# An attention stage in another order, with the even- and odd-headed queries made by ScalarE

## The chip, the cores and the metric

One core of a Trainium2 chip runs the whole program. The metric is the device time of one execution in microseconds (us): 1606.84 us, the median of three runs (1604.77 to 1612.58).

## What is computed

Eight batches of 1024 rows of 256 numbers pass through one adaptive-norm block: a linear attention with 16 heads of 16, then a feed-forward with one shared and 32 routed experts, each row going to the one with the largest gate logit. Cut to what matters:

```python
mod = silu(c) @ wmod                       # six vectors of 256 for each batch
h = layernorm(x) * (1 + ca) + sa
q, k, v = split(h @ W_qkv.T)               # 16 heads of 16
q = (elu(q) + 1) * scale;  k = elu(k) + 1
# causal linear attention, state S = sum of k v^T, Z = sum of k
num = tril(q k^T) v + q S
den = max(rowsum(tril(q k^T)) + q Z, 1e-6)
x = x + ga * (num / den) @ W_out.T         # ga kept away from 0
h2 = layernorm(x) * (1 + cb) + sb
x = x + gb * (shared(h2) + sigmoid(top) * routed(...))   # expert = argmax(h2 @ gate_w)
```

## The kernel before

`build` calls `attention`, then the routing and the two expert stages. The change touches `attention` alone. There each engine runs its own written order of work, tied to the others by semaphores: `wait(engine, name, value)` holds an engine's queue until another has counted that far. No scheduler moves anything. `batches` (L357) runs `body` for batch 0 and 1 written out, then in a loop whose body holds two batches, then once more for what is left over. A body goes through 8 tiles of 128 rows (`i`, here "tile 0" to "tile 7"); q, k and v are made for pairs of tiles, one pair ahead. At each tile PE does this, in order:

- `scores` (L431 on) for tile i into PSUM `pS4`, with the pair's k and the queries in an even- and an odd-headed copy, the other heads' rows being zero (`q_even_odd`)
- even tiles: `x_transpose` of the next pair into `pQ`; odd tiles: `k_rows`, the transpose of k
- `project` of tile i-2: o times the output weights, gated by the batch (`wo_hi`, `wo_lo`), into `pO`. All large products are three products of a leading and a remaining part (`mm3`, L85 to L87)
- odd tiles: the k product of the next pair
- `sums` of tile i-1: state times q, masked scores times v, and the new state; on even tiles with `denominators` (L459) in the middle of it
- tiles 3 to 6: `h2_transpose` of a pair of rows of the batch before
- even tiles: the q product of the next pair, then `spread_denominators` (L468), which turns the widened reciprocals into `pS4`; odd tiles: the v product
- tiles 3 to 6: `logits` of the gate

ScalarE (ACT) empties most of PSUM: `modulate`, the copy of the scores to `A` (L629), `elu_parts` (exp and relu: ek, rk or eq, rq), `v_rows` (L609), `den_wide` (L644), `den_all` (L649), `krow`, and from SBUF the norms (`norm` L572, `norm2` L582) and `o_hi` (L619). VectorE (DVE) does the mask of the first quarter of the scores, `h_lo`, `o_lo`, the residual and its statistics, `kT` and `qT`, the running sums of k (`k_sums`, L762: a copy of the carry and two scans), the state, `invert` (two small operations) and `o`. GpSimd (POOL) makes `q_even_odd` (`spread_q`, L672), masks the other three quarters of the scores (L695), `qz`, and the second layer's `h2s` and `h` with their DMA; on tile 0 also the gated output weights. There are two buffers of `wo_hi` and `wo_lo`, so that the next batch's can be made on tile 0 while the last two tiles of the batch before are still to be projected. The reciprocal root of the second norm is 12 small operations in a chain on DVE and one more, at tile 2 ahead of the mask.

Of the kernel before, what the change touches and what calls it, by code (L numbers as in the profile page):

```python
# [35 lines left out]
X = 32  # L36
# [102 lines left out]
def attention(nc, scope, g):  # L139
# [13 lines left out]
    wo_hi, wo_lo = [sb(f"wo_hi{n}", [P, EC, E], F32R) for n in range(2)], [sb(f"wo_lo{n}", [P, EC, E], F32R) for n in range(2)]  # L153
# [162 lines left out]
    stat2 = sb("stat2", [P, 6])  # L316
    mean2, shift2, rstd2 = sb("mean2", [P, TB, 2]), sb("shift2", [P, TB]), sb("rstd2", [P, TB])
# [6 lines left out]
    def ps(name, shape):  # L324
# [11 lines left out]
             "newton2 xn2_done lg_out sc_selected k_done_el q_el h2_scaled h2_done "  # L336
# [32 lines left out]
    with nc.Block() as block:  # L369
        @block.sync  # L370
        def _(sp):
            zero = X1[:, NT:NT + 4, :]

            def body(b, first, last, slot):
# [20 lines left out]
        def _(pe):  # L395
# [49 lines left out]
            def project(b, i, free, wo):  # L445
                wait(pe, "wo_ready", b + 1 if i >= 0 else b)
                wait(pe, "olo", tiles(b, i))
                wait(pe, *free)
                for c in range(EC):
                    mm = mm3(pe, pO[:, 0:E], (o_hi[i % 2][:, c, :], o_lo[i % 2][:, c, :]),  # L450
                             (wo_hi[wo][:, c, :], wo_lo[wo][:, c, :]), c == 0, c == EC - 1)
                mm.then_inc(s["pr_done"], 1)

            def denominators(b, p, start=False):
                wait(pe, "qz_done", pairs(b, p))
                wait(pe, "den_ok", pairs(b, p - 1))
                for t in range(2):
                    for c in range(EC):
                        mm = pe.matmul(pN[:, 1, 0, t * H + c * HC:t * H + (c + 1) * HC], qz[p % 2][:, c, t * P:t * P + P], blocks[:, :, 0],  # L459
                                       start=start and t == 0 and c == 0, stop=True, skip_group_check=True)  # L460
                mm.then_inc(s["den_done"], 1)

            def spread_denominators(b, p):
                wait(pe, "den_widened", pairs(b, p))
                wait(pe, "sc_masked", tiles(b, 2 * p))
# [6 lines left out]
            def sums(b, i, next_pair=None):  # L472
# [7 lines left out]
                if next_pair is not None:  # L480
                    denominators(*next_pair)
# [35 lines left out]
            def body(b, first, last, slot):  # L517
                for i in range(TB):
# [8 lines left out]
                    if not behind(2):  # L527
                        normed = 3 <= i - 1 < 3 + PB and not first
                        project(b, i - 2, ("lg_out", pairs(b - 1, i - 4)) if normed else ("x1_done", tiles(b, i - 3)),
                                slot if i >= 2 else 1 - slot)  # L530
                    if i % 2 and not last:
                        qk(b, p + 1, E, "k_done", ("krow_out", pairs(b, p)))
                    if not behind(1):
                        sums(b, i - 1, (b, p) if i % 2 == 0 and not last else None)
                    elif i == 0 and not last:
                        denominators(b, 0, start=True)
                    if 3 <= i < 3 + PB and not first:
                        u = i - 3
# [11 lines left out]
                    if 3 <= i < 3 + PB and not first:  # L550
                        logits(b - 1, i - 3)
# [11 lines left out]
        def _(act):  # L563
# [40 lines left out]

            def v_rows(b, p, i):
# [6 lines left out]
            def body(b, first, last, slot):  # L612
                for i in range(TB):
# [6 lines left out]
                    if not last:  # L620
# [9 lines left out]
                        if i == 0:  # L630
                            wait(act, "wo_scaled", b + 1)
                            wait(act, "pr_done", tiles(b - 2, TB - 1))
                            act.activation(wo_hi[slot][:, :, :], wo_gated[:, :, :], ACT.Copy).then_inc(s["wo_led"], 1)
                        if i % 2:
                            elu_parts(b, p + 1, "k_done", ek, rk, ("k_done_el", pairs(b, p)), "k_parts")
                    if 3 <= i < 3 + PB and not first:
                        wait(act, "ht_done", pairs(b - 1, i - 3))
                        wait(act, "lg_done", pairs(b - 1, i - 4))
                        act.activation(h2T[:, :, :, :].rearrange("p t c l -> p (t c l)"), pO[:, :], ACT.Copy).then_inc(s["h2T_out"], 1)
                    if not last:  # L640
                        if i % 2 == 0:
# [4 lines left out]
                            elu_parts(b, p + 1, "q_done", eq, rq, ("q_el", pairs(b, p)), "q_parts")  # L646
# [6 lines left out]
                    if 2 <= i < 2 + PB and not first:  # L653
                        norm2(b - 1, i - 2)
# [6 lines left out]
            v_rows(0, 0, None)  # L661
            batches(act, body)

        @block.gpsimd
        def _(pool):
            def spread_q(b, p, last_use):

                wait(pool, "q_el", pairs(b, p))
                wait(pool, "sc_done", last_use)
                apart(pool, noted, b)  # L670
                for h in range(2):
                    ins = pool.tensor_scalar(q_even_odd[p % 2][:, :, h, :], qT[p % 2][:, :, :], parity[:, h:h + 1], None, ALU.mult)  # L672
                ins.then_inc(s["q_spread"], 1)

# [5 lines left out]
            def body(b, first, last, slot):  # L680
                for i in range(TB):
                    p = i // 2
                    if not last:
# [6 lines left out]
                        if i % 2:  # L690
                            spread_q(b, p + 1, tiles(b, i - 2))
# [5 lines left out]
                        if i == 0:  # L697
                            wait(pool, "wo_led", b + 1)
                            wait(pool, "pr_done", tiles(b - 2, TB - 1))
                            apart(pool, noted, b)  # L700
                            pool.tensor_tensor(wo_lo[slot][:, :, :], wo_gated[:, :, :], wo_hi[slot][:, :, :], ALU.subtract).then_inc(s["wo_ready"], 1)
                        if i % 2:
                            q_times_sums(b, p + 1)
                    if 2 <= i < 2 + PB and not first:
                        u = i - 2
# [21 lines left out]
            spread_q(0, 0, 0)  # L727
# [6 lines left out]
        def _(dve):  # L734
# [30 lines left out]
            def invert(b, p):  # L765
                wait(dve, "den_done", pairs(b, p))
                dve.tensor_scalar(den[:, :, :], pN[:, 1, 0, 0:2 * H].rearrange("p (t h) -> p t h", t=2), DEN_MIN, None, ALU.max).then_inc(s["den_ok"], 1)
# [4 lines left out]
            def body(b, first, last, slot):  # L772
                for i in range(TB):
# [5 lines left out]
                    if i == 2 and not first:  # L779
                        wait(dve, "mv2", tiles(b - 1, TB - 1))  # L780
                        wait(dve, "xn2_done", pairs(b - 2, PB - 1, 2))
# [849 lines left out]
```

## Time and profile before

| what | value |
|---|---|
| median of three runs | 1606.84 us |
| the profiled execution | 1613.77 us, span 1612.2 us |
| busy over the span | PE 84%, DVE 47%, ACT 40%, POOL 52% |
| attention, first scores to the last batch's end | 41.9 to 703.6 us |
| PE, mean granted clock of the execution | 0.917 |

Starts are counted from the span's start. A busy PE is not PE at its peak, since matmuls overlap and their ends are modelled. The granted clock is a share of 2.4 GHz; the records know two levels, 1.00 and 0.5 (1.2 GHz). A wait is named by what ended it: `<- DVE o_lo` means that PE stood until o_lo was counted; "issue" means that the profile shows nothing that it waited for.

### The profile page before, as it was taken

To read this page: it belongs to the slowest core of one execution; us is meant where nothing else is said; L and a number is where in the kernel's file an instruction comes from. 1 tells how busy PE (TensorE), PEld (TensorE's weight loads), DVE (VectorE), ACT (ScalarE), POOL (GpSimd) and SP (SyncE) were. 2 spreads that over 40 slices of the span, in tenths; PEclk is the share of its full clock that TensorE was granted. 3 is DMA by queue.
4 is the path that set the end of the run, shared out by engine and by line. 5 is a ranking of instruction groups with operands and counts; after the bars stand their busy time and mean duration, and the time that the engine had idled before them with its cause. 6 is when DMAs were issued, how large, how long until landed. Compare 5 with 4: busy or idle time off the path is not lost. (4 is left out here: it accounts for less than half of the span.)

```text
span 1612.2 us, 31674 instructions
## 1 busy us (share of the span) xinstructions
PE 1357.6 (84%) x10036; PEld 1150.1 (71%) x10037; DVE 758.4 (47%) x1467; ACT 645.9 (40%) x1149; POOL 837.2 (52%) x632
## 2 busy tenths in 40 slices
PE   4888888988898888852798959988999889978997
PEld 2767767777787777751577848877878778757886
DVE  3676666565656565645577622211212112114666
ACT  2464555565656555632232213322323223222332
POOL 2444546474647465643036766456654654605664
PEclk8798898999899989975799979999999999998998
DMA  6600200101010201002224443444443444413543
GB/s 202 211 2 8 79 2 24 64 33 57 21 67 22 68 21 67 21 27 78 79 85 160 156 166 125 169 143 132 167 166 123 166 157 143 157 44 110 164 138 108
DMA packets 94678, 158.42 MB, mean 98 GB/s; under 512 B 7512, under 2 KB 72536, under 8 KB 94304
## 3 DMA queue, kind: packets, MB, share of 16 engines
q1 hardware_dynamic: 59872, 99.70, 18.4%
q0 software_dynamic: 11008, 33.57, 6.4%
q10 hardware_dynamic: 23680, 23.60, 4.5%
q8 instruction: 72, 1.18, 0.3%
q14 instruction: 46, 0.38, 0.1%
HBM read 103.85 MB, written 52.99 MB: 97 GB/s over the span
## 5 line engine op out<-in xcount | busy, mean ns | idle before, releaser
L1459 POOL TENSOR_TENSOR w_hi<-raw,nought 128x1024 fp32r<-128x1024 f32 x64 | 121.2, 1894 | 184.7 <-DMA raw<-in_rw 172.0
L1596 DVE TENSOR_TENSOR r_prod<-r_U,r_act_g 128x512 f32<-128x512 f32 x84 | 58.1, 692 | 271.5 <-ACT r_act_g L1558 264.1
L1515 PE MATMUL r_D<-w_down,aT 128*128 x672 | 159.2, 380 | 1.6 <-ACT r_ys L1572 1.6
L672 POOL TENSOR_SCALAR q_even_odd<-qT,parity 128x512 f32<-128x512 f32 x66 | 106.5, 1624 | 93.8 <-DVE qT L752 93.2
L1461 POOL TENSOR_TENSOR w_lo<-raw,w_hi 128x1024 fp32r<-128x1024 f32 x64 | 151.8, 2371 | 5.0
L1558 ACT ACTIVATE r_act_g<-r_G 128x512 f32<-128x512 f32 x84 | 50.2, 597 | 252.2 <-PE r_U L87 252.2
L695 POOL TENSOR_SCALAR_AFFINE_SELECT A<-A 128x1536 f32<-128x1536 f32 x64 | 101.1, 1580 | 83.1 <-ACT A L629 82.9
L1515 PEld LDWEIGHTS r_D<-w_down,aT 128*128 128x128 f32 x672 | 121.2, 190 | 15.2 <-issue 2.2
L1074 POOL DMA_INDIRECT slot_rows<-s_to_scale,s_where x64 | 71.8, 1122 | 86.3 <-DVE s_where L1225 68.4
L85 PE MATMUL r_G<-w_hi,x_lo 128*128 x168 | 77.0, 459 | 36.9 <-POOL w_lo L1461 30.7
L441 PE MATMUL pS<-q_even_odd,kT 32*128 32x256 f32 x1024 | 76.0, 411 | 29.2 <-ACT den_all L649 22.5
L1590 DVE TENSOR_TENSOR x_lo<-r_X,x_hi 128x256 fp32r<-128x256 f32 x84 | 35.7, 425 | 129.4 <-ACT x_hi L1549 129.3
L629 ACT ACTIVATE A<-pS 128x1536 f32<-128x1536 f32 x64 | 92.3, 1442 | 0.0
L1108 POOL DMA_INDIRECT s_got<-slot_results,s_where x64 | 69.0, 1078 | 43.5 <-POOL s_where L1105 43.5
L1170 ACT ACTIVATE s_act_g<-s_pG 128x512 f32<-128x512 f32 x64 | 38.3, 599 | 132.4 <-PE s_pU L87 132.4
L85 PE MATMUL pQ<-h_hi,wq_lo 128*128 128x256 f32 x264 | 82.9, 314 | 9.2 <-DVE h_lo L738 6.3
L85 PE MATMUL pO<-wo_hi,o_lo 128*128 128x256 f32 x128 | 44.4, 347 | 51.2 <-DVE o_lo L778 29.6
L85 PE MATMUL s_pY<-sw_hi,s_a_lo 128*128 128x256 f32 x256 | 74.9, 293 | 14.8 <-DVE s_gated L1211 11.3
L711 POOL TENSOR_TENSOR h2s<-xn,sc 128x512 f32<-128x512 f32 x32 | 41.5, 1298 | 78.6 <-ACT xn L582 78.6
L86 PE MATMUL pQ<-h_lo,wq_hi 128*128 128x256 f32 x264 | 78.5, 297 | 0.0
L490 PE MATMUL pN<-A,v_pad 128*32 128x128 f32 x2048 | 78.3, 300 | 0.0
L87 PE MATMUL pQ<-h_hi,wq_hi 128*128 128x256 f32 x264 | 78.2, 296 | 0.0
(214 smaller groups left out, 3975.1 us busy)
## 6 DMA issues: line engine op xcount, KB each, us to landing
raw<-in_rw SPq DMA_DIRECT2D x64, 512.0 KB, 5.4
w_down<-in_rw SPq DMA_DIRECT2D x32, 512.0 KB, 3.7
slot_rows<-X SPq DMA_DIRECT2D x24, 512.0 KB, 5.7
r_rows<-slot_rows ACTq DMA_DIRECT2D x44, 256.0 KB, 2.9
slot_results<-r_ys ACTq DMA_DIRECT2D x42, 256.0 KB, 2.9
X<-in_x SPq DMA_DIRECT2D x8, 1024.0 KB, 12.5
h_rows<-h POOLq DMA_DIRECT2D x32, 256.0 KB, 2.6
s_rows<-h_rows SPq DMA_DIRECT2D x16, 512.0 KB, 4.5
```

What stands on the lines that cost most here:

```text
L85: pe.matmul(out, lhs[1], rhs[0], start=start, stop=False, **kw)
L86: pe.matmul(out, lhs[0], rhs[1], start=False, stop=False, **kw)
L87: return pe.matmul(out, lhs[0], rhs[0], start=False, stop=stop, **kw)
L441: mm = pe.matmul(pS4[:, j, c * 2 * P:(c + 1) * 2 * P].rearrange("p (h l) -> p h l", h=2), kT[p % 2][r, c, l], q_even_odd[p % 2][r, c, :, l ...
L490: mm = pe.matmul(pN[32 * j:32 * j + 32, 0, c, :], v32, A[i % 2][:, j, c * 2 + eo, :], start=i % TB == 0 and c == 0 and eo == 0, stop=True, ...
L629: act.activation(A[i % 2][:, 1:4, :, :].rearrange("p n h l -> p n (h l)"), pS4[:, 1:4, :], ACT.Copy).then_inc(s["sc_copied"], 1)
L672: ins = pool.tensor_scalar(q_even_odd[p % 2][:, :, h, :], qT[p % 2][:, :, :], parity[:, h:h + 1], None, ALU.mult)
L695: pool.affine_select(out=a, in_=a, compare_op=ALU.is_ge, fill=0.0, base=0, pattern=[[0, 12], [1, P]], channel_multiplier=-1).then_inc(s["s ...
L1074: pool.indirect_dma_start(out=xs_d, out_offset=bass.IndirectOffsetOnAxis(ap=where[n][:, t:t + 1], axis=0), in_=to_scale[n][:, t, :], in_of ...
L1459: pool.tensor_tensor(w_hi[:, k, w], raw[k][:, w], nought[:, :].broadcast_to([P, W3]), ALU.add).then_inc(w_lead, 1)
L1461: pool.tensor_tensor(w_lo[:, k, w], raw[k][:, w], w_hi[:, k, w], ALU.subtract).then_inc(w_ready, 1)
L1515: mm = pe.matmul(pD[:, 0:E], aT[k % 2][:, j, :], w_down[:, bass.ds(slot, 1), j * E:(j + 1) * E].rearrange("p a w -> p (a w)"), start=j == ...
```

## The change

- The loop of `batches` holds one batch, and the output weights have one buffer: `wo_hi` (ACT) and `wo_lo` (POOL) are made on tile 1, behind the last projection of the batch before.
- `denominators` leaves the middle of `sums`, goes ahead of it and writes to `pS4` in place of `pN`. `spread_denominators` goes ahead of the q product, `invert` behind `split` on DVE, and `den_all` ahead of `eq` and `rq` on ACT.
- DVE makes `o` ahead of the state and the running sums of k; the chain of the reciprocal root moves from the head of tile 2 to its end, reading a copy of the means (`mean2_kept`).
- `h2_transpose`, its evacuation and `logits` move from tiles 3 to 6 to tiles 4 to 7, `norm2` and POOL's part of it from 2 to 5 to 3 to 6.
- `spread_q` moves from POOL to ACT, as a copy with a scale by partition, on odd tiles behind `norm`, which itself moves ahead of `v_rows`.

Its core:

```diff
     def batches(eng, body):
-        body(0, True, False, 0)
-        body(1, False, False, 1)
-        with eng.Fori(1, B // 2) as m:
-            for k in range(2):
-                body(m * 2 + k, False, False, k)
-        body(B, False, True, 0)
+        body(0, True, False)
+        body(1, False, False)
+        with eng.Fori(2, B) as b:
+            body(b, False, False)
+        body(B, False, True)
...
-            def denominators(b, p, start=False):
+            def denominators(b, p):
                 wait(pe, "qz_done", pairs(b, p))
-                wait(pe, "den_ok", pairs(b, p - 1))
+                wait(pe, "sc_masked", tiles(b, 2 * p))
...
                     if i % 2 and not last:
                         qk(b, p + 1, E, "k_done", ("krow_out", pairs(b, p)))
+                    if i % 2 == 0 and not last:
+                        denominators(b, p)
                     if not behind(1):
-                        sums(b, i - 1, (b, p) if i % 2 == 0 and not last else None)
...
+                        sums(b, i - 1)
...
                         if i % 2 == 0:
+                            spread_denominators(b, p)
                             qk(b, p + 1, 0, "q_done", ("h32_done", pairs(b, p + 1)))
-                            spread_denominators(b, p)
...
+            def spread_q(b, p, last_use):
+
+                wait(act, "q_el", pairs(b, p))
+                wait(act, "sc_done", last_use)
+                for h in range(2):
+                    ins = act.activation(q_even_odd[p % 2][:, :, h, :], qT[p % 2][:, :, :], ACT.Copy, scale=parity[:, h:h + 1])
+                ins.then_inc(s["q_spread"], 1)
...
                         if i % 2:
                             elu_parts(b, p + 1, "k_done", ek, rk, ("k_done_el", pairs(b, p)), "k_parts")
...
+                            norm(b, p + 2)
+                            spread_q(b, p + 1, tiles(b, i - 2))
+                        else:
                             wait(act, "den_inv", pairs(b, p))
...
                             act.activation(den_all[p % 2][:, :, :, :].rearrange("p t c l -> p (t c l)"), pS4[:, 0, :], ACT.Copy).then_inc(s["den_out"], 1)
+                            elu_parts(b, p + 1, "q_done", eq, rq, ("q_el", pairs(b, p)), "q_parts")
                         else:
                             v_rows(b, p + 1, i)
-                            norm(b, p + 2)
...
-                for h in range(2):
-                    ins = pool.tensor_scalar(q_even_odd[p % 2][:, :, h, :], qT[p % 2][:, :, :], parity[:, h:h + 1], None, ALU.mult)
...
                         if i % 2 == 0:
                             split(b, p + 1)
+                            invert(b, p)
...
                         k_sum(b, p + 1, i)
-                        sum_k(b, p + 1)
                     if not behind(1):
                         j = i - 1
+                        wait(dve, "num_done", tiles(b, j))
+                        wait(dve, "den_out", pairs(b, j // 2))
...
+                    if i % 2 and not last:
+                        sum_k(b, p + 1)
+                    if i == 2 and not first:
+                        wait(dve, "mean2_kept", b)
```

Three places show how the written orders move. First PE, on an even tile without h2, from `sums` on; before (each `L85` begins the q product, twelve matmuls of which three stand here):

```order
L479 MATMUL pN<-qT,S 128x128 x2
L459 MATMUL pN<-blocks,qz 128x8 x4
L490 MATMUL pN<-A,v_pad 32x128 x16
L497 MATMUL pSt<-v_pad,krow 128x128 x2
L85 MATMUL pQ<-h_hi,wq_lo 128x256
L86 MATMUL pQ<-h_lo,wq_hi 128x256
L87 MATMUL pQ<-h_hi,wq_hi 128x256
```

and now:

```order
L461 MATMUL pS<-blocks,qz 128x8 x4
L480 MATMUL pN<-qT,S 128x128 x2
L489 MATMUL pN<-A,v_pad 32x128 x16
L496 MATMUL pSt<-v_pad,krow 128x128 x2
L469 MATMUL pS<-ident,den_wide 128x128 x4
L85 MATMUL pQ<-h_hi,wq_lo 128x256
```

The transposes of `den_wide` stood behind all twelve and stand ahead of them now; the denominators went ahead of the sums.

Second ACT, on tile 3 of the first batch with its next even tile; `xn` is the norm of the next pair, `h` the modulation on the even tile. Before:

```order
L624 ACTIVATE krow<-pQ 128x512
L629 ACTIVATE A<-pS 128x1536
L602 ACTIVATE ek<-pQ 128x512
L603 ACTIVATE rk<-pQ 128x512
L609 ACTIVATE v_pad<-pQ 128x16x2x16
L572 ACTIVATE xn<-X,shift,rstd 128x256 x2
L619 ACTIVATE o_hi<-o 128x256
L591 ACTIVATE h<-pQ,shiftT,scaleT 128x256 x2
```

and now:

```order
L629 ACTIVATE krow<-pQ 128x512
L634 ACTIVATE A<-pS 128x1536
L599 ACTIVATE ek<-pQ 128x512
L600 ACTIVATE rk<-pQ 128x512
L569 ACTIVATE xn<-X,shift,rstd 128x256 x2
L607 ACTIVATE q_even_odd<-qT,parity 128x2x256 x2
L614 ACTIVATE v_pad<-pQ 128x16x2x16
L624 ACTIVATE o_hi<-o 128x256
```

Norm and copies of the queries come between `rk` and the value rows, and `o_hi` behind all of them.

Third DVE, on the same odd tile from `kT` on (the `BN` rows are the statistics of later batches, in batches 0 and 1 alone). Before:

```order
L744 SCALAR_TENSOR_TENSOR kT<-ek,rk 128x512
L759 COPY k_carry<-k_sums 128x2
L762 SCALAR_TENSOR_TENSOR k_sums<-kT,k_carry,zero_row 128x256 x2
L809 TENSOR_TENSOR S<-pSt,blocks 128x256
L816 TENSOR_TENSOR o<-pN,den_all 128x256
L175 BN_STATS stats<-X 128x6 x3
L178 BN_AGGR mean<-stats 128x2 x3
L778 TENSOR_TENSOR o_lo<-o,o_hi 128x256
```

and now:

```order
L743 SCALAR_TENSOR_TENSOR kT<-ek,rk 128x512
L808 TENSOR_TENSOR o<-pN,den_all 128x256
L810 TENSOR_TENSOR S<-pSt,blocks 128x256
L758 COPY k_carry<-k_sums 128x2
L761 SCALAR_TENSOR_TENSOR k_sums<-kT,k_carry,zero_row 128x256 x2
L175 BN_STATS stats<-X 128x6 x3
L178 BN_AGGR mean<-stats 128x2 x3
L777 TENSOR_TENSOR o_lo<-o,o_hi 128x256
```

`o` comes right behind `kT`, the running sums behind the state.

## Rows read from the trace of the kernel before

**Rows 1.** Busy time by batch: stretch, us, PE, PEld, DVE, ACT, POOL, granted clock, DMA.
```profile
41.90:115.07 73.17, 62.63 (x666) 52.91 (x665) 46.99 (x146) 40.23 (x65) 32.12 (x23) 0.89 0.32 109
115.07:208.00 92.93, 75.69 (x777) 66.78 (x780) 63.86 (x168) 48.62 (x82) 47.71 (x35) 0.87 0.12 38
208.00:297.41 89.41, 75.34 (x761) 66.12 (x753) 54.12 (x123) 47.40 (x81) 45.86 (x35) 0.87 0.12 40
...
376.96:461.23 84.27, 74.46 (x765) 65.58 (x765) 48.72 (x104) 46.47 (x78) 44.66 (x33) 0.88 0.13 42
461.23:540.72 79.49, 65.61 (x765) 57.31 (x765) 48.32 (x106) 49.46 (x85) 49.15 (x36) 1.00 0.13 45
...
625.00:703.60 78.60, 65.59 (x765) 57.26 (x764) 48.79 (x107) 49.74 (x85) 47.91 (x35) 1.00 0.06 19
```

**Rows 2.** Waits of PE, 461.23 to 540.8: us in total, times, longest.
```profile
PE pS L441 <- issue: 3.3, 1, 3.3
PE pO L85 <- DVE o_lo L778: 3.3, 3, 2.0
PE pS L441 <- ACT den_all L649: 2.5, 4, 0.9
PE pO L85 <- issue: 2.0, 3, 1.0
PE pS L468 <- ACT den_wide L644: 1.4, 2, 1.1
PE pQ L401 <- ACT xn L572: 1.2, 2, 0.6
```

**Rows 3.** Timeline of ACT, tiles 1 and 2: start, duration in us.
```profile
475.75 0.59 ACT L603 ACTIVATE rk<-pQ 128x512 f32<-128x512 f32 x1
...
478.82 1.08 ACT L572 ACTIVATE xn<-X,shift,rstd 128x256 f32 x2
479.81 0.41 ACT L619 ACTIVATE o_hi<-o 128x256 fp32r<-128x256 f32 x1
```

**Rows 4.** Timeline of PE, tile 2.
```profile
478.22 1.15 PE L441 MATMUL pS<-q_even_odd,kT 32*128 32x256 f32 x16
...
480.77 0.36 PE L85 MATMUL pO<-wo_hi,o_lo 128*128 128x256 f32 x1 [0.16 <-issue]
...
484.52 0.38 PE L85 MATMUL pQ<-h_hi,wq_lo 128*128 128x256 f32 x1
```

**Rows 5.** Timeline of DVE, tiles 1 and 2.
```profile
476.37 0.69 DVE L744 SCALAR_TENSOR_TENSOR kT<-ek,rk 128x512 f32<-128x512 f32 x1 [1.40 <-ACT rk L603]
...
477.30 1.40 DVE L762 TENSOR_TENSOR_SCAN k_sums<-kT,k_carry,zero_row 128x256 f32<-128x256 f32 x2
...
478.93 0.42 DVE L816 TENSOR_TENSOR o<-pN,den_all 128x256 f32<-128x256 f32 x1
480.24 0.42 DVE L778 TENSOR_TENSOR o_lo<-o,o_hi 128x256 fp32r<-128x256 f32 x1 [0.90 <-ACT o_hi L619]
480.58 0.17 DVE L65 TENSOR_SCALAR work<-mean 128x8 f32<-128x8 f32 x1
...
483.00 0.17 DVE L783 SCALAR_TENSOR_TENSOR shift<-mean,rstd 128x8 f32<-128x8 f32 x1
```

**Rows 6.** Groups, of ACT (461 to 541) and of the page (whole span).
```profile
L596 ACT ACTIVATE h_hi<-h 128x512 fp32r<-128x512 f32 x4 | 2.5, 630 | 0.1
...
L672 POOL TENSOR_SCALAR q_even_odd<-qT,parity 128x512 f32<-128x512 f32 x66 | 106.5, 1624 | 93.8 <-DVE qT L752 93.2
```

**Rows 7.** Timeline of POOL and DVE, tile 3.
```profile
489.77 1.27 POOL L711 TENSOR_TENSOR h2s<-xn,sc 128x512 f32<-128x512 f32 x1 [3.90 <-ACT xn L582]
...
494.24 3.12 POOL L672 TENSOR_SCALAR q_even_odd<-qT,parity 128x512 f32<-128x512 f32 x2
...
489.94 1.38 DVE L778 TENSOR_TENSOR o_lo<-o,o_hi 128x256 fp32r<-128x256 f32 x1 [1.07 <-ACT o_hi L619]
...
496.54 2.87 DVE L762 TENSOR_TENSOR_SCAN k_sums<-kT,k_carry,zero_row 128x256 f32<-128x256 f32 x2
```

More of the change, by code:

```diff
@@ L152, in attention @@
     wo_raw, wo_gated = sb("wo_raw", [P, EC, E]), sb("wo_gated", [P, EC, E])
-    wo_hi, wo_lo = [sb(f"wo_hi{n}", [P, EC, E], F32R) for n in range(2)], [sb(f"wo_lo{n}", [P, EC, E], F32R) for n in range(2)]
+    wo_hi, wo_lo = sb("wo_hi", [P, EC, E], F32R), sb("wo_lo", [P, EC, E], F32R)
     gate = sb("gate", [P, EC, X])
@@ L372, in _, with body @@
             zero = X1[:, NT:NT + 4, :]
-            def body(b, first, last, slot):
+            def body(b, first, last):
                 if not first:
@@ L470, in spread_denominators, with sums @@
                 mm.then_inc(s["den_spread"], 1)
-            def sums(b, i, next_pair=None):
+            def sums(b, i):
                 p, t = (i % TB) // 2, i % 2
@@ L515, in logits, with body @@
                 mm.then_inc(s["lg_done"], 1)
-            def body(b, first, last, slot):
+            def body(b, first, last):
                 for i in range(TB):
@@ L527, in body @@
                     if not behind(2):
-                        normed = 3 <= i - 1 < 3 + PB and not first
-                        project(b, i - 2, ("lg_out", pairs(b - 1, i - 4)) if normed else ("x1_done", tiles(b, i - 3)),
-                                slot if i >= 2 else 1 - slot)
+                        project(b, i - 2)
                     if i % 2 and not last:
                         qk(b, p + 1, E, "k_done", ("krow_out", pairs(b, p)))
+                    if i % 2 == 0 and not last:
+                        denominators(b, p)
                     if not behind(1):
-                        sums(b, i - 1, (b, p) if i % 2 == 0 and not last else None)
[L535 to L538, printed above, removed]
+                        sums(b, i - 1)
+                    if 4 <= i and not first:
+                        u = i - 4
                         if not last:
@@ L610, in v_rows, with body @@
                                pQ[:, :].rearrange("p (j e d) -> p j e d", j=2 * HP, e=2), ACT.Copy).then_inc(s["v_out"], 1)
-            def body(b, first, last, slot):
+            def body(b, first, last):
                 for i in range(TB):
@@ L645, in body @@
                                            ACT.Copy).then_inc(s["den_widened"], 1)
-                            elu_parts(b, p + 1, "q_done", eq, rq, ("q_el", pairs(b, p)), "q_parts")
+                    if 4 <= i and not first:
+                        wait(act, "ht_done", pairs(b - 1, i - 4))
+                        wait(act, "lg_done", pairs(b - 1, i - 5))
+                        act.activation(h2T[:, :, :, :].rearrange("p t c l -> p (t c l)"), pO[:, :], ACT.Copy).then_inc(s["h2T_out"], 1)
+                    if 3 <= i < 3 + PB and i % 2 and not first:
+                        norm2(b - 1, i - 3)
+                    if not last:
+                        if i % 2 == 0:
                             wait(act, "den_spread", pairs(b, p))
@@ L661, in _ @@
             v_rows(0, 0, None)
+            spread_q(0, 0, 0)
             batches(act, body)
@@ L678, in q_times_sums, with body @@
                 pool.tensor_tensor(qz[p % 2][:, :, :], qT[p % 2][:, :, :], k_sums[:, :, :], ALU.mult).then_inc(s["qz_done"], 1)
-            def body(b, first, last, slot):
+            def body(b, first, last):
                 for i in range(TB):
@@ L696, in body @@
                                            pattern=[[0, 12], [1, P]], channel_multiplier=-1).then_inc(s["sc_selected"], 1)
[L697 to L701, printed above, removed]
                         if i % 2:
                             q_times_sums(b, p + 1)
-                    if 2 <= i < 2 + PB and not first:
-                        u = i - 2
+                    if 3 <= i < 3 + PB and not first:
+                        u = i - 3
                         if u == 0:
@@ L770, in invert, with body @@
                 dve.reciprocal(den_rec[:, :, :], den[:, :, :]).then_inc(s["den_inv"], 1)
-            def body(b, first, last, slot):
+            def body(b, first, last):
                 for i in range(TB):
@@ L828, in body @@
                             first_norm(dve, lo, lo + 3 * TB + 4 * b, (2 + b) * NEWTON_OPS)
-                    if 3 <= i < 3 + PB and not first:
-                        u = i - 3
-                        wait(dve, "lg_done", pairs(b - 1, u))
-                        dve.tensor_copy(LG[:, bass.ds((b - 1) * TB + 2 * u, 2), :], pO[:, 0:2 * X].rearrange("p (t x) -> p t x", t=2)).then_inc(s["lg_out"], 1)
             split(0, 0)
```

79 lines of the change are left out of this document (35 added, 44 removed).

## The prediction, made before the change was timed

> **What bounds the kernel now.** I read first the busy time cut at the batch borders, since the change touches the attention stage alone. That stage runs from 42 to 704 us; the routing and the expert stages behind it stay as they are. A batch is 8 tiles, 0 to 7. Six of the eight batches (2 to 7) run from 208.0 to 703.6, 495.6 us or 82.6 each [rows 1]. The first of them takes 89.4 us at a granted clock of 0.87; the others are of two kinds, 79.5 us at 1.00 and 84.3 us at 0.88 [rows 1]. PE is the busiest engine in all, and it works in a written order: where it waits, the batch gets longer. So the second view is what PE waited for in one batch at full clock (461.2 to 540.8): 13.7 us in six kinds, 3.3 of them one gap at the loop's jump back, 3.3 for o_lo, 2.5 for den_all, 2.0 put down to issue ahead of the same product as o_lo's, 1.4 for den_wide, 1.2 for xn [rows 2]. Without these a batch would be 79.5 - 13.7 = 65.8 us. The dearer kind of batch is the one that begins with the jump back: its low clock costs 84.3 - (79.5 - 3.3) = 8.1 us. So two things are for sale: PE's waits, and the stretches at 1.2 GHz.
>
> **What the change does to each wait.** I go by a common walk over the border of tiles 1 and 2, with times behind the end of rk (476.34, r below) [rows 3]. Now PE starts the scores of tile 2 at r + 1.9 and the projection at r + 4.4, 2.55 later [rows 4].
>
> *den_all and den_wide (2.5 + 1.4).* The four small products and the spreading transposes move ahead of the query product, and ScalarE copies den_all before it takes eq and rq. From the projection's start to the query product lie 3.75 us now [rows 4], about half of it the sums, which then stand between denominators and transposes; in that time DVE's two small operations and ScalarE's widening (0.6 us, as rk) fit. Both waits go, except where the second norm precedes the widening (tiles 4, 6), which I take at 0.
>
> *xn (1.2).* The rows' norm (two operations, 1.08 us, of which 0.1 overlaps the next) [rows 3] runs ahead of the value rows, in time that ScalarE idled. This wait goes. The next transpose must then await v_out, which comes behind the copies (below).
>
> *What comes in place of den_all on tiles 1 and 3.* PE no longer waits ahead of the odd scores, so it reaches k_rows 1.1 us after the query product, just as rq ends (eq and rq at 0.59, as rk, overlapping by 0.1) [rows 3], and the projection 0.4 later. DVE has then still q_sum (0.65 as kT) and o_lo (0.4) to do [rows 5, 3]: ready 2.2 us after the product, wanted at 1.5. With the wait at k_rows I take 0.95 us at tile 1. At tile 3 the thirteen small operations of the reciprocal root (480.58 to 483.17) [rows 5] stand ahead of q_sum instead of ahead of the mask: they end about when rq does, so 1.1. On tiles 5 and 7 the gate logits lie between, and cover it.
>
> *The copies of the queries.* 66 operations of 1.6 us leave POOL [rows 6], two for each pair of tiles. On ScalarE no such row exists. From below a pair takes 1.15 us: two conversions of 512 elements from SBUF, 0.63 each [rows 6], overlapping by 0.1. From above, 1.5: xn, with scale and bias by tile, takes 0.59 for 256 elements (1.08 for two), 256 more cost 0.63 - 0.41, the difference of h_hi and o_hi [rows 3, 6], so 0.81 each. The far bound is POOL's own 3.1 for the pair [rows 7]. I take 1.35, since the copy has an SBUF source and a scale by tile. Then the scores of tile 2 wait until r + 1.0 + 1.35 = r + 2.35, 0.4 later than now; the same at tile 4. At tiles 6 and 0 the logits ahead of the scores cover it.
>
> *o_lo (3.3 + 2.0).* DVE now does o right after kT and leaves the scans (1.40 us) [rows 5] for last, so they end at r + 2.95 (kT, o, S as o, the carry and the scans, each less its overlap). ScalarE's o_hi follows copies and value rows: r + 2.35 + 0.5 + 0.4 = r + 3.25 (value rows as rk). POOL's product qz starts on the scans' end, so it is there just before o_lo. What that costs is in the trace: o_lo took 1.38 us where POOL's h2s (1.27) had begun 0.2 earlier, against the usual 0.42 [rows 5, 7], so it sits out the POOL operation and ends 0.3 after it. Behind a qz of 1.3 us o_lo ends at r + 4.65; PE wants it at r + 2.35 + 1.8 = r + 4.15. I take 0.2 for tile 2, between this 0.5 and none where o_lo comes first. At tile 4 the norm of the second layer lies also on ScalarE, h2s follows qz, and o_lo ends at r + 5.95 against r + 4.4: 1.55, or 0.3 where it slips in between; I take 1.2. At tile 6: between 0.3 and 1.1, 0.8. In return the copies no longer hold up the scans: at tile 3 they took 2.87 us beside POOL's copies, against 1.40 [rows 7, 5].
>
> The Trainium skill (SBUF — State Buffer, "Who interferes with whom") has it that a DVE instruction with two SBUF inputs and a GpSimd instruction that reads SBUF exclude each other, whichever starts first. The rows of o_lo and of the scans agree with it. Were it not to hold, the three o_lo terms (2.2 us) would fall to 0.3 and the forecast by some 11 us.
>
> *The loop.* The body was two batches, now it is one: jumps back ahead of batches 3 to 7, five in place of two, 3.3 us each by the row of 3.3 "issue" [rows 2]. That is 10 us against the change, and more if the clock falls after each.
>
> The Trainium skill (Runtime: NRT & Kernel Launch, "Instruction fetch mechanics") says that a taken branch out of the fetched window waits for a fetch, which speaks against a loop with more jumps; the gap of 3.3 agrees. Were the gap to vanish with the shorter body, the forecast would fall by 16 us.
>
> *Single output weights.* wo_hi moves from tile 0 to tile 1 of ScalarE and wo_lo with it on POOL. Their first reader is the projection in tile 2, over 8 us later: nothing, the cover being that whole tile. Without the cover it would be one wait of about 2 us a batch. The shift of the logits and h2 from tiles 3-6 to 4-7 moves PE's work but adds none; POOL, free of 3.1 us for each two tiles, is ahead of it.
>
> **The sum.** Waits of a batch after: tile 1 0.95, tile 2 0.4 + 0.2, tile 3 1.1, tile 4 0.4 + 1.2, tile 6 0.8: 5.05 us, between 2.7 and 6.9 by the bounds, besides the jumps. Low clock: 0 to 8.1 us a batch [rows 1]; each batch now begins with the gap but its other waits are shorter, so 3. Six batches: 6 x (65.8 + 5.05 + 3) + 5 x 3.3 = 459.6, against 495.6: -36. In batches 0 and 1 DVE also takes the statistics of 3 tiles in each step, between q_sum or the scans and o_lo, so its chain sets PE's pace there, and the earlier transposes save little: batch 0 (73.2) +1, from -5 to +3, batch 1 (92.9) -3, from -12 to +4 [rows 1]. Together -38. The profiled execution of 1613.8 us would come to 1575.8; it stands 0.4% above the median of the three runs, 1606.8, and from that the forecast is **1569 us**. The forecast's own range is 1545 to 1592.
>
> **The rivals.** *More is won:* o_lo always goes ahead of POOL and the clock stays up: waits 2.7, loss 0, -68 in the six batches and -8 in batch 1, 1531 us. For it: the batch at 461.2 has full clock in spite of a 2.0 us wait [rows 1, 2]. Against: ScalarE's o_hi is late by my own walk.
>
> *It cancels:* waits 6.9, low clock 6: 6 x 78.7 + 16.5 = 488.7, -7, with batch 0 +1, 1601 us. For it: a batch that begins with the gap runs at 0.88 [rows 1].
>
> *Slower, by PE's clock:* the jump at the head of every batch and then the waits at tiles 3 and 4 bring more low stretches than batches 4 and 6 have. At a loss of 11.5 us the six batches take 6 x 82.4 + 16.5 = 510.9, +15, 1622 us. It turns to slower at 9 us a batch, just above the 8.1 of the batches that have the gap now. Against: in those PE waited for o_lo up to 2 us, in mine no wait but the jump reaches that.
>
> **How the numbers follow.** Forecast 0.55, more 0.17, cancel 0.14, slower 0.14. About 0.5% (8 us) is what a measurement of this kernel can tell from none. The first two are faster by more: 0.72; same 0.14; slower 0.14. The range of 8 in 10 goes from 1540, which leaves out about 0.06 of the larger gain, to 1610, which takes in the case that cancels and leaves out the slower one.
>
> **What would show it.** Right: no PE wait for den_all; den_wide and xn near none; q_even_odd on ACT at 0.6 to 0.8 us each; scans at 1.4 us on all tiles without POOL beside them; five gaps of 3.3 us; batches of 75 to 80 us. Wrong: PE waiting for ScalarE's q_even_odd or v_pad by over 1 us at even tiles (the copies cost more than 1.5), o_lo waits over 1.5 us at each even tile, or a granted clock under 0.88 from batch 2 on.

## The result, and the profile after

The changed kernel takes 1530.42 us (median of four runs, 1527.61 to 1532.77) against 1609.71 before (four runs, 1604.77 to 1615.11): a ratio of 0.9506, interval 0.9465 to 0.9547. The direction was forecast, the size was not: 1569 us had been expected, 1540 to 1610, and 1530 lies below the range. The profiled execution took 1532.49 us, its span 1531.0.

Busy time of the changed kernel by batch, with the columns of [rows 1]:

```profile
43.39:117.65 74.26, 62.87 (x664) 53.64 (x664) 45.88 (x138) 46.02 (x74) 17.88 (x12) 0.89 0.29 99
117.65:200.76 83.11, 69.80 (x765) 60.96 (x764) 55.94 (x166) 53.82 (x91) 34.50 (x27) 0.94 0.13 43
200.76:277.38 76.62, 68.89 (x766) 60.01 (x765) 48.21 (x124) 52.66 (x90) 33.61 (x27) 0.96 0.14 46
277.38:347.43 70.05, 65.70 (x765) 57.21 (x764) 43.78 (x105) 52.82 (x90) 33.67 (x27) 1.00 0.14 49
347.43:417.50 70.07, 65.75 (x766) 57.24 (x765) 43.84 (x105) 52.80 (x90) 33.70 (x27) 1.00 0.14 49
```

Batches 3 to 7 are all alike, 70.04 to 70.11 us at a granted clock of 1.00; the alternation of 79.5 and 84.3 us in [rows 1] is gone. POOL is busy 33.7 us in a batch in place of the 49 of the shorter kind, ACT 52.8 in place of 49.5.

What PE waited for in one of them, 347.43 to 417.55 (total, times, longest), beside [rows 2]:

```profile
PE pO L85 <- issue: 2.3, 5, 0.8
PE pS L441 <- ACT q_even_odd L607: 0.6, 1, 0.6
PE pQ L428 <- ACT rq L600: 0.4, 2, 0.2
PE pQ L401 <- ACT v_pad L614: 0.3, 1, 0.3
PE pO L85 <- DVE o_lo L777: 0.3, 1, 0.3
PE pS L461 <- POOL qz L680: 0.2, 1, 0.2
PE pO L506 <- DVE X L794: 0.2, 1, 0.2
```

The gap of 3.3 "issue" at L441, den_all, den_wide and xn are gone. What is left is 4.31 us, and 70.05 - 4.31 = 65.74, the 65.8 from which the prediction started.

The border of tiles 1 and 2 on ACT in the same batch, to set beside [rows 3]:

```profile
360.51 0.59 ACT L600 ACTIVATE rk<-pQ 128x512 f32<-128x512 f32 x1
360.99 1.09 ACT L569 ACTIVATE xn<-X,shift,rstd 128x256 f32 x2
361.97 1.33 ACT L607 ACTIVATE q_even_odd<-qT,parity 128x512 f32<-128x512 f32 x2
363.19 0.59 ACT L614 ACTIVATE v_pad<-pQ 128x512 f32<-128x512 f32 x1
363.67 0.42 ACT L624 ACTIVATE o_hi<-o 128x256 fp32r<-128x256 f32 x1
```

A pair of copies takes 1.33 us, forecast 1.35 on an engine for which no row existed; o_hi starts 2.57 behind the end of rk (361.10) and ends 2.99 behind it, where the walk had 3.25.

DVE and POOL at two places: tile 2 and tile 6 of that batch.

```profile
362.41 0.85 DVE L758 COPY k_carry<-k_sums 128x2 f32<-128x2 f32 x1
363.29 1.40 DVE L761 TENSOR_TENSOR_SCAN k_sums<-kT,k_carry,zero_row 128x256 f32<-128x256 f32 x2
364.60 0.40 DVE L777 TENSOR_TENSOR o_lo<-o,o_hi 128x256 fp32r<-128x256 f32 x1
...
399.72 1.41 DVE L777 TENSOR_TENSOR o_lo<-o,o_hi 128x256 fp32r<-128x256 f32 x1 [0.28 <-ACT o_hi L624]
```

```profile
361.21 2.02 POOL L700 TENSOR_SCALAR_AFFINE_SELECT A<-A 128x1536 f32<-128x1536 f32 x1
364.85 1.29 POOL L680 TENSOR_TENSOR qz<-qT,k_sums 128x512 f32<-128x512 f32 x1 [1.62 <-DVE k_sums L761]
...
399.57 1.27 POOL L711 TENSOR_TENSOR h2s<-xn,sc 128x512 f32<-128x512 f32 x1
```

On tile 2 o_lo begins 0.25 ahead of qz, takes its usual 0.40 and costs nothing. On tile 6 it starts 0.15 behind h2s and takes 1.41 us, as the row of 1.38 did before [rows 7]. The scans are at 1.40 where POOL's copies used to stretch them to 2.87.

Behind those 0.25 us stands a delay that the prediction did not have: the copy k_carry takes 0.85 us beside POOL's select, against 0.16 on tile 4, so the scans end 3.59 behind the end of rk where the walk had 2.95, and qz starts on their end. With the scans ahead of o, in an experiment below, qz does start first, 0.63 ahead of o_lo, which then takes 0.92 us.

**Where the time came from.** The span fell by 81.2 us. Batches 2 to 7 take 426.9 us (200.76 to 627.70) in place of 495.6: -68.7. Batch 1 gives -9.8, of which PE's busy time, at a clock of 0.94 in place of 0.87, is 5.9 and shorter waits 3.9. (This cuts the kernel before at 208.00, as [rows 1] do; its first scores of batch 2 start at 207.40, so 0.6 us of PE's busy time goes over from batch 1 to batch 2.) Batch 0 gives back 1.1, the first scores come 1.5 later (they wait 2.0 us for the first copies, now on ACT), and what follows the attention is 5.3 shorter, 903.3 us against 908.6. Nothing in those stages was changed, and the 5.3 lies within their own spread: counted from the scores of the last tile, the changed kernel and its seven variants below that cut no matmul take 907.4 to 922.2 us to the end.

### The profile page after: what moved, and what is told of

The parts are those of the page before. It is cut to its first block and busy times, and to the rows that moved or that the text cites. A ratio compares the mean times of both kernels' runs of the same rounds, so it can differ in the third digit from the quotient of the medians.

```text
span 1531.0 us, 31737 instructions
## 1 busy us (share of the span) xinstructions
PE 1328.0 (87%) x10035; PEld 1121.7 (73%) x10037; DVE 722.3 (47%) x1475; ACT 686.5 (45%) x1215; POOL 728.7 (48%) x566
## 5 line engine op out<-in xcount | busy, mean ns | idle before, releaser
L85 PE MATMUL r_G<-w_hi,x_lo 128*128 x168 | 76.6, 456 | 35.2 <-POOL w_lo L1461 32.4
L680 POOL TENSOR_TENSOR qz<-qT,k_sums 128x512 f32<-128x512 f32 x33 | 42.1, 1275 | 124.1 <-DVE k_sums L761 124.1
L85 PE MATMUL s_pY<-sw_hi,s_a_lo 128*128 128x256 f32 x256 | 74.3, 290 | 14.6 <-DVE s_gated L1211 11.2
L85 PE MATMUL pQ<-h_hi,wq_lo 128*128 128x256 f32 x264 | 80.5, 305 | 4.5 <-DVE h_lo L737 2.5
L441 PE MATMUL pS<-q_even_odd,kT 32*128 32x256 f32 x1024 | 75.2, 408 | 5.9 <-ACT q_even_odd L607 5.6
L1175 ACT ACTIVATE s_a_hi<-s_prod 128x512 fp32r<-128x512 f32 x64 | 40.5, 632 | 82.6 <-DVE s_prod L1198 81.0
L85 PE MATMUL pO<-wo_hi,o_lo 128*128 128x256 f32 x128 | 41.6, 325 | 41.2 <-issue 33.8
L1572 ACT ACTIVATE r_ys<-r_D 128x256 f32<-128x256 f32 x84 | 32.3, 385 | 91.1 <-PE r_D L1515 91.1
```

The costliest lines, as they stand in the source:

```text
L85: pe.matmul(out, lhs[1], rhs[0], start=start, stop=False, **kw)
L441: mm = pe.matmul(pS4[:, j, c * 2 * P:(c + 1) * 2 * P].rearrange("p (h l) -> p h l", h=2), kT[p % 2][r, c, l], q_even_odd[p % 2][r, c, :, l ...
```

## The experiments

Each ratio is to runs of the kernel before on the same chip: 1613.18 us for the first four experiments, 1607.16 for the next four; for the last two that run took 1605.15. A batch's length is taken from first scores to first scores, as above.

**Two batches in the loop again** (all else as changed; the weights stay single):

```diff
-        with eng.Fori(2, B) as b:
-            body(b, False, False)
+        with eng.Fori(1, B // 2) as m:
+            for k in range(2):
+                body(m * 2 + k, False, False)
```

> The changed kernel with one thing undone: the loop's body holds two batches again, so the jumps back stand ahead of batches 4 and 6 alone. Theory A (the gap of 3.3 us belongs to the longer body, and the low clock follows the gap): the gap is back ahead of batches 4 and 6, low clock behind it; 1530 + 2 x 3.3 = 1537 us if the gap alone costs, up to 1530 + 2 x (3.3 + 8.1) = 1553 us with the clock. Theory B (gap and low clock came from the old order's waits): no gap, six batches of 70 us, 1530 us within 4.

Measured: 1549.73 us (1546.12 to 1551.06), ratio 0.9600 (0.9540 to 0.9659). Its batches 3 to 6, then the first row of PE at the head of batch 4:

```profile
275.79:352.72 76.93, 67.56 (x765) 58.75 (x765) 45.78 (x107) 53.03 (x90) 34.77 (x28) 0.97 0.14 47
352.72:426.63 73.91, 69.68 (x764) 60.66 (x764) 42.83 (x103) 52.64 (x89) 32.17 (x25) 0.94 0.14 47
426.63:501.69 75.06, 65.65 (x766) 57.20 (x765) 44.82 (x107) 52.93 (x90) 35.30 (x28) 0.98 0.15 49
501.69:573.30 71.61, 67.32 (x765) 58.47 (x765) 42.62 (x103) 52.63 (x89) 32.20 (x25) 0.98 0.15 49
```

```profile
352.72 2.09 PE L442 MATMUL pS<-q_even_odd,kT 32*128 32x256 f32 x16 [4.91 <-issue]
```

The four batches take 297.5 us against 280.2 in the changed kernel. Two gaps, 4.91 and 4.97, are 9.9 of the 17.3 (each stands in the batch that it ends); the other 7.4 is PE's busy time (270.2 against 262.9), in batches 3, 4 and 6. So the gap is back, dearer than 3.3, at waits that are otherwise nearly unchanged, and a low clock follows it: 0.50 to 0.53 from the head of batch 4 to 362. The low clock is not the gap's alone, though: batch 3, which begins without a gap, already has 1.9 us more of busy time, at 0.63 from 296 to 300, behind waits of 0.60 and 0.44 us.

**The old order with a loop of one batch** (the kernel before with the loop above and single weights made on tile 1; nothing else):

```diff
-        with eng.Fori(1, B // 2) as m:
-            for k in range(2):
-                body(m * 2 + k, False, False, k)
+        with eng.Fori(2, B) as b:
+            body(b, False, False)
...
-                        if i == 0:
+                        if i == 1:
                             wait(act, "wo_scaled", b + 1)
```

> The kernel before with two things of the change alone: one batch in the loop's body, and (which that needs) one buffer of output weights, made on tile 1. Theory A: no gap at any jump, batches 4 and 6 at a clock of 1.00 like 3, 5 and 7: 1607 - 2 x 3.3 - 2 x 8.1 = 1584 us, a little less if batch 2 gains too. Theory B: the low clock comes from the old order's waits of 2 us, so it stays in some batches: 1600 us or more; the gap goes or stays without changing that.

Measured: 1606.68 us (1595.83 to 1629.93, ten runs), ratio 0.9961 (0.9916 to 1.0007). Batches 3, 4 and 6:

```profile
296.96:379.34 82.38, 70.16 (x765) 61.64 (x765) 50.08 (x106) 47.90 (x81) 46.94 (x35) 0.94 0.12 41
379.34:457.10 77.76, 65.61 (x765) 57.30 (x765) 50.01 (x106) 47.93 (x81) 46.94 (x35) 1.00 0.13 44
...
537.99:623.42 85.43, 73.29 (x765) 63.97 (x765) 51.12 (x106) 47.99 (x81) 47.29 (x35) 0.90 0.12 40
```

No gap at any jump, and yet nothing measurable is gained: batches with nearly the same 12 us of waits take 77.8 to 85.5 us, at clocks of 1.00 to 0.90 (the profiled execution took 1618.55 us, more than the median). The old order loses clock without any gap; that its long waits bring it down is argued, since the same waits stand in a batch at 1.00. So the gap goes with the loop, and the loop alone does not explain the result. The new order with two batches in the loop gave 0.9600, the larger part of it; the product of the two ratios, 0.956, is not apart from the 0.9506 of both together by these intervals.

**No loop at all** (the changed kernel, `for b in range(2, B)` in place of `Fori`):

> The changed kernel with no loop in the attention: all eight batches are written out, so there is no jump at all. If a jump over a body of one batch costs nothing (theory A), the time is that of the changed kernel within 4 us, 1526 to 1534. If the jump still has a price that is hidden in other waits (theory B), up to 5 x 1 us less, 1525 us.

Measured: 1537.00 us (1532.32 to 1543.54), ratio 0.9516 (0.9455 to 0.9576), batches 3 to 5 of 70.11 to 70.14 us at 1.00. The time is 3 us above the 1526 to 1534 expected for a jump without a price, and not the less that a hidden price would give; the profiled execution, 1543.54 us, reaches its last scores 1.1 us later than the changed kernel and spends the rest behind the attention. The jump back over one batch costs nothing that can be seen.

**The copies back on POOL** (all else as changed):

```diff
-                            spread_q(b, p + 1, tiles(b, i - 2))
...
         def _(pool):
+                        if i % 2:
+                            spread_q(b, p + 1, tiles(b, i - 2))
```

> The changed kernel with the copies of the queries back on POOL, ahead of its other work on odd tiles as before. By the walk of the prediction: ScalarE loses 1.33 us a pair, so the waits for q_even_odd (0.59) and v_pad (0.33) of a batch go, while the pair of 3.1 us on POOL holds the scans up on tiles 3 and 5 (2.9 for 1.4 us) and o_lo with them: between -1 and +2 us a batch, 1522 to 1546 us. If the move to ScalarE is where the gain is, the copies back on POOL cost 4 us a batch or more: 1560 us and over.

Measured: 1547.11 us (1544.79 to 1552.03), ratio 0.9597 (0.9536 to 0.9658). The median lies just above what the first theory allowed and far from the second. Waits of PE, 352.62 to 424.1:

```profile
PE pO L85 <- issue: 4.0, 5, 1.5
PE pO L85 <- DVE o_lo L779: 0.6, 1, 0.6
PE pS L461 <- POOL qz L679: 0.4, 2, 0.2
PE pQ L428 <- ACT rq L600: 0.4, 2, 0.2
```

The waits for q_even_odd and v_pad go, those ahead of the projection grow from 2.6 to 4.6: 5.4 us in all, batches of 71.5 (one of 72.0 at 0.98). Moving the copies is worth some 1.4 us a batch, a small part of what the change brings. In batch 0 it is worth 5.0 (79.3 us here, 74.3 in the changed kernel), of which the first scores, 2.6 us earlier here, take back a half.

**Spreading transposes late** (behind the q product, `den_all` behind `eq` and `rq`, as before the change):

```diff
-                            spread_denominators(b, p)
                             qk(b, p + 1, 0, "q_done", ("h32_done", pairs(b, p + 1)))
+                            spread_denominators(b, p)
```

> The changed kernel with the spreading transposes behind the query product again and den_all behind eq and rq; the denominators stay ahead of the sums. Theory A (walk of the prediction): the waits for den_all come back (2.5 us a batch), those for den_wide do not, and the waits that took their place at tiles 1 and 3 (0.19 + 0.39 + 0.19 + 0.76) go: about +1 us a batch, 1530 to 1545 us. Theory B (this step is the main gain): +3.9 us a batch, 1560 us or more.

Measured: 1542.80 us (1535.14 to 1546.76), ratio 0.9596 (0.9550 to 0.9642); batches 3 to 6 of 72.3 us. Two rows of PE's waits, 350.95 to 423.2:

```profile
PE pS L441 <- ACT den_all L662: 3.6, 4, 1.3
PE pO L85 <- issue: 0.8, 2, 0.5
```

den_all returns with 3.6 us, and 1.5 of "issue" and 0.4 of rq go: waits of 6.1 against 4.3, and a batch 2.3 longer. The time is within what the first theory allowed.

**Running sums of k first** (`sum_k` right behind `k_sum` on DVE, as before):

```diff
                         k_sum(b, p + 1, i)
+                        sum_k(b, p + 1)
...
-                    if i % 2 and not last:
-                        sum_k(b, p + 1)
```

> The changed kernel with DVE's running sums of k ahead of o and the state again. Theory A (o_hi on ScalarE, behind norm, copies and value rows, is what o_lo waits for): o comes 1.6 us later, o_hi a few tenths, 0 to 1.5 us a batch, 1530 to 1543 us. Theory B (o ahead of the scans is the main gain, since o_lo's waits were 5.3 us of the old 13.7): o_lo waits of 1 us and more at each even tile, 1560 us or more.

Measured: 1541.96 us (1538.34 to 1546.20), ratio 0.9600 (0.9561 to 0.9638). Waits are 4.9 us, with up to 1.13 ahead of the projection at tiles 2 and 4 and 0.25 to 0.5 for den_wide; batches 3 to 6 take 70.5 to 73.7 us, the longer ones at a lower clock. Here, too, the first theory held.

**The norm behind the value rows** (ACT, as before):

```diff
-                            norm(b, p + 2)
                             spread_q(b, p + 1, tiles(b, i - 2))
...
                             v_rows(b, p + 1, i)
+                            norm(b, p + 2)
```

> The changed kernel with the rows' norm behind the value rows again, the copies of the queries staying ahead of them. Theory A: the wait for q_even_odd at tile 2 (0.59) goes, the wait for xn comes back at the even tiles where ScalarE ends late (0.6 to 1.1 us at each, with o_hi a little earlier or later): +1 to +3 us a batch, 1535 to 1555 us. Theory B: it is indifferent where the norm stands as long as the copies are early: 1526 to 1534 us.

Measured: 1563.32 us (1560.63 to 1567.99), ratio 0.9737 (0.9698 to 0.9775): dearer than either theory allowed. Batches 3 and 4, then the waits of batch 3:

```profile
284.07:361.38 77.31, 71.43 (x765) 62.58 (x765) 44.96 (x105) 53.32 (x90) 33.41 (x27) 0.91 0.13 44
361.38:433.96 72.58, 66.69 (x766) 58.21 (x765) 44.55 (x105) 53.19 (x90) 33.49 (x27) 0.98 0.14 47
```

```profile
PE pO L85 <- issue: 3.8, 5, 1.3
PE pQ L401 <- ACT xn L569: 1.2, 2, 0.6
```

Waits grow by 1.6 us, to 5.87, the batch by 2.5 or 7.3. The other 1.0 to 5.7 is busy time of PE at a lower clock. What is new is where the waits lie: 0.59 for xn and, one transpose later, 1.13 or 1.26 ahead of the projection. That their nearness brings the clock down was not tried by itself.

**A version after what the waits show** (the changed kernel; `q_sum` moves behind the next odd tile's o_lo and mask, the statistics of later batches into DVE's idle stretches, the copies ahead of the norm):

```diff
                             spread_q(b, p + 1, tiles(b, i - 2))
+                            norm(b, p + 2)
...
                             invert(b, p)
+                        else:
+                            q_sum(b, p + 1, i - 1)
...
+                    if i % 2:
+                        later_moments(b, i)
```

> The changed kernel with three more moves: q_sum behind the next odd tile's o_lo and mask, the statistics of later batches (batches 0 and 1) in DVE's idle stretches, and the copies of the queries ahead of the norm. If the waits left are what the walk says, 0.39 + 0.76 + 0.34 + 0.59 go in each of six batches (12 us), and 1.7 us at each odd tile and part of 0.6 at each even tile of batches 0 and 1 (10 us): 1505 to 1515 us. If other waits take their place: 1525 us or more.

Measured: 1514.87 us (1512.94 to 1517.90), ratio 0.9429 (0.9395 to 0.9464), faster than both kernels. Batches 0, 1 and 4:

```profile
42.87:109.78 66.91, 61.39 (x665) 52.09 (x665) 48.82 (x143) 46.07 (x74) 17.99 (x12) 0.91 0.32 109
109.78:186.84 77.06, 68.72 (x765) 59.93 (x764) 58.75 (x166) 53.63 (x91) 35.06 (x27) 0.96 0.13 45
...
334.27:403.32 69.05, 65.82 (x765) 57.21 (x764) 44.09 (x105) 52.85 (x90) 33.67 (x27) 1.00 0.14 49
```

The first two batches give 13.4 us (74.26 + 83.11 against 66.91 + 77.06), with waits of 7.1 and 8.0 us in place of 13.4 and 13.3 (the 2.0 ahead of the first scores counted in). Batches 4 and 5 give 1.0 each; 3 and 6, at 0.98, lose 0.6. So the time is inside the expected 1505 to 1515, but by another sum: the first two batches give more than the 10 us expected of them, and batches 3 to 6 together 0.7 where 2 us each had been expected. Which of the three edits gives how much was not taken apart.

**More instructions in a body of one batch.** The first three experiments leave two readings: the gap belongs to two batches in a body, or to more instructions than PE holds. In the changed kernel no instruction packet at all is moved from 277.4 to 627.7, batches 3 to 7; the queues of that stretch are two:

```profile
q1 hardware_dynamic: 9207, 9.73, 8.4%
q0 software_dynamic: 1600, 5.24, 4.2%
```

In the kernel before, 297.4 to 700, two more stand there (packets, MB, share):

```profile
q8 instruction: 37, 0.61, 0.7%
q14 instruction: 23, 0.19, 0.1%
```

The old order with one batch in the loop moves none either (296.96 to 700). So two kernels keep one batch in the body and cut matmuls: the first those of the value product in two, the second those of query, key and value products in four.

```diff
                 for t in range(2):
-                    for c in range(EC):
+                    for n in range(2):
+                        for c in range(EC):
...
-                        mm = mm3(pe, pQ[:, t * E:(t + 1) * E], (h_hi[:, c, l], h_lo[:, c, l]),
+                            mm = mm3(pe, pQ[:, e], (h_hi[:, c, l], h_lo[:, c, l]),
```

> The changed kernel with each matmul of the value product cut into two of 128 columns: 24 x 4 = 96... of 765 matmuls a batch, 48 more (813), each with a weight load. Theory A, the gap at the jump back is PE's fetch of instructions that its own memory no longer holds: in the changed kernel batches 3 to 7 fetched no instruction packet at all, against 37 and 23 before, and 813 matmuls a batch still fit. So 0 packets on both instruction queues in batches 3 to 7, no gap at the heads, batches longer by the cut matmuls alone (70 to 76 us). Theory B, the gap hangs on the two batches in a body and not on PE's instructions: the same here.

> The changed kernel, loop of one batch, with each matmul of the query, key and value products cut into four of 64 columns: 144 x 3 = 432 more matmuls a batch (1197 against 765), each with a weight load. The time itself says nothing (the cut matmuls add 20 to 80 us a batch); the heads of batches 3 to 7 and the instruction queue do. Theory A, the gap is PE's fetch: the kernel written out took 32 packets for five batches of 765 matmuls, 6.4 each, so 1197 are some 10; the body of two batches, 13, fetched anew in each turn. If 10 are more than PE's memory holds, about 10 packets a batch on the first instruction queue and a gap of 3 to 5 us at each head of batches 4 to 7, in a body of one batch. Theory B: no gap, and 0 packets in batches 3 to 7.

Measured, one run each: 1587.38 us and 2304.59 us, so the times carry little; the heads and the packets do. The first was expected to fit and does not. Its batches 3 and 4, the largest wait of PE there, and its instruction packets in batches 3 to 7:

```profile
287.56:365.91 78.35, 71.54 (x812) 63.28 (x813) 42.65 (x105) 52.98 (x89) 33.47 (x26) 0.98 0.14 45
365.91:444.59 78.68, 71.61 (x812) 63.43 (x813) 42.67 (x105) 52.98 (x89) 33.48 (x26) 0.96 0.14 45
```

```profile
PE pS L444 <- issue: 3.6, 1, 3.6
```

```profile
q8 instruction: 44, 0.72, 0.9%
```

48 more matmuls, with a weight load each, and every head from batch 3 on has a gap of 3.58 to 3.90 us again, in a body of one batch; 44 packets, 8.8 a batch, in place of none. Only PE's instructions were added, and only q8 moves. Two of its packets move 4.3 to 4.9 us ahead of the first scores at each of the five heads, and so they do ahead of the two gaps of the two-batch run and the two of the kernel before. So the gap is PE's fetch, and the changed kernel's body lies only a little below the point where it begins. A fetch by itself costs nothing that can be seen: the kernel without a loop moved 32 such packets in batches 3 to 7, at 70.1 us a batch. The second kernel moved 53 packets in its batches 3 to 7, as expected, but shows gaps of 1.6 to 2.0 us, and at three of its five heads only, where 3 to 5 at each had been expected; its clock is 0.75 over the whole run, and that a slower PE leaves the fetch more time is only argued.

The Trainium skill (Runtime: NRT & Kernel Launch, "Instruction fetch mechanics") gives PE an instruction memory of 128 KiB, refilled in blocks of 16 KiB, and lets a taken branch wait for a fetch when its target lies outside the current window of two pages. The block agrees: 0.72 MB / 44 = 16.4 KB a packet. The window of two pages does not: by the 32 packets above a batch is 6.4 packets or 105 KB, and the jump back over it moved no packet and left no gap. Nor do the rows place the limit at the 131 KB of that memory: at the same rate 813 matmuls come to 6.8 packets or 111 KB (an estimate from the 6.4), and that body is fetched in every turn; the 8.8 packets of a turn are more than one body. Why the limit lies between 765 and 813 matmuls stays open.

## Why the prediction missed

**What failed: the price of the jump back.** It was taken as 3.3 us for each of five jumps, 16.5 us, from a row of a body of two batches [rows 2]. That row prices a fetch, and this body of one batch fetches nothing: no gap at any of the five jumps. The prediction gave the sum for this case, 16 us less, but no chance of its own. With the kernel of 48 more matmuls the assumed state exists: five gaps of 3.6 to 3.9 us.

**What fell with it: the low clock.** 3 us a batch were set aside since "each batch now begins with the gap". Batches 3 to 7 run at 1.00; batch 2 loses 3.2 us of busy time (68.89 against 65.70). That makes 18 - 3.2 = 15 us. The step behind it was wrong too: it put the 8.1 us of the dearer batches down to the jump. In batch 4 of the kernel before (376.96 to 461.23) the granted clock is 0.71 and 0.59 behind the gap, up to 382, then 1.00 up to 404, and low again later: 0.69 at 404 to 408, 0.50 and 0.75 at 420 to 428, 0.51 at 445 to 450, behind waits of 0.82 us for den_all and of 1.80 and 2.02 for o_lo. By these figures (an estimate: the missing share of the clock times the length) some 1.7 us belong to the stretch behind the gap. With 48 more matmuls batch 3 has 0.50 to 0.56 for 3.4 us behind its gap of 3.77 and 1.00 from there on. The two-batch experiment shows gap and low clock together in the new order; the old order with one batch shows that the clock also falls without a gap, where PE waits 12 us a batch.

**Mis-sized: the waits.** 5.05 us were forecast, 4.31 measured:

| tile | forecast | measured | by what |
|---|---|---|---|
| 1 | 0.95 | 0.58 | rq 0.19, issue ahead of the projection 0.39 |
| 2 | 0.4 + 0.2 | 0.59 + 0.19 | q_even_odd; qz, not o_lo |
| 3 | 1.1 | 0.95 | rq 0.19, issue 0.76 |
| 4 | 0.4 + 1.2 | 0.33 + 0.33 + 0.17 | v_pad; issue ahead of the projection; X |
| 5 | 0 | 0.34 | issue |
| 6 | 0.8 | 0.51 | issue ahead of the projection |
| 0 | 0 | 0.32 | o_lo |

The largest miss is tile 4: the 0.3 that the prediction named beside the 1.55. On tile 2 o_lo came first by 0.25 us, with scans that ended 0.64 later than the walk had them: that it cost nothing there is in part luck. The total is 0.74 lower, 4.4 us in six batches. Batch 2 waits 3.4 more, 3.47 of it for o_lo at its tile 0, where DVE's chain of the first norm for later rows (202.46 to 205.29 in the timeline) stands ahead of it.

The six batches were 32.7 us below the forecast: 16.5 + 15 + 4.4 - 3.4, to a rounding. Batch 1 adds 6.8 (forecast -3, measured -9.8, mostly clock), start and tail 3.8; together 43.3, from 1575.8 to the profiled 1532.5. Seen against the rival that gave 1531 us, the number agrees and the clock stayed up, but the rest of the mechanism does not agree: that rival had waits of 2.7 and kept the gaps, two errors that nearly cancel.

**What held:** the 65.8 us without waits; the end of den_all, den_wide and xn as waits (den_all returns with 3.6 us and xn with 1.2 where their part of the change was undone); 1.33 us for a pair of copies; the scans at 1.40; and that o_lo sits out a POOL operation of the same moment. The Trainium skill (SBUF — State Buffer, "Who interferes with whom") states this exclusion between VectorE and GpSimd for reads of SBUF; o_lo with 1.41 us beside h2s agrees.

**What stays open:** why the low clock takes some batches and not others at the same waits (77.8 and 85.4 us in the old order with one batch in the loop), and what each part of the new order gives that no experiment undid, the denominators ahead of the sums among them.

## What to carry to other kernels

A gap at a loop's jump back is priced by whether the body still has to be fetched, not by the number of jumps: read the instruction queue's packets inside the loop first, and count what an edit does to the body's instructions. Undo the parts of a set of edits one by one before naming the one that pays: one batch in the loop alone gave a ratio of 0.9961, the new order with two batches 0.9600, both 0.9506. And before a low clock is put down to one gap, look where in the batch it lies: here most of it stood behind other waits.

## What the runs showed of the hardware

- PE's body of 765 matmuls with its loads and waits ran five times without one instruction packet; with 813 it took 8.8 packets a batch and stood 3.6 to 3.9 us at each head. Two batches in a body stood 3.3 us in the old order and 4.9 in the new.
- Behind a gap the granted clock was low at first: 0.50 to 0.56 for 3.4 us with 813 matmuls (batch 3), 0.50 to 0.53 for 9.3 us with two batches in the body (batch 4).
- A copy of two columns on DVE took 0.85 us beside POOL's select, and 0.16 at two other places of the same batch.
- Moving one norm by two places added 1.6 us of waits and up to 5.7 us of PE's busy time, at a granted clock of 0.91 in place of 1.00.
- A value matmul cut from 256 to 128 columns kept its duration in the profile: means of 0.28 us against 0.28 to 0.30. PE's busy time in a batch grew by 5.8 us, part of it at a lower clock (0.96 to 0.98).
